# Operands of 64 and 96 rows filled up with zero rows to 128

### What does this kernel compute?

```python
U = (mu @ W_dec + b_dec).reshape(B, IN_DIM + 1, K)          # K = 30
param = einsum('bik,kj->bij', U, V)                         # weight and bias
x = x + einsum('bsd,bde->bse', x, param[:, :-1, :]) + param[:, -1, :][:, None, :]

h = ln(x, pw_g[pathway_ids], pw_b[pathway_ids])
h = ln(h, cp_g[compartment_ids], cp_b[compartment_ids])     # 5 classes
t = ln(x, tm_g[time_steps], tm_b[time_steps])               # 5 classes
s = ln(x, ms_g[scale_type], ms_b[scale_type])               # 3 classes
m, n, r = (x + mlp_ln(state, ...)[:, None, :] for three small state vectors)
cat = concatenate([w[0] * h, w[1] * t, w[2] * m, w[3] * n, w[4] * r, w[5] * s])
y = ln(silu(cat @ int_W1 + int_b1) @ int_W2 + int_b2, int_g, int_be)
out = x + y
```

### What was edited?

Tiles that held 64 or 96 rows get 128, and the matmuls that read them take all 128 rows on the side that is summed over. The rows that are new hold zeros: `cpb_raw` and `tab` are zeroed whole as before, over more rows; `Vraw` gets one memset of its last 32 rows; the last 64 rows of `OHr` are a copy of zeroed rows of `tab`; `int_b2` comes with zero rows from the host. Two waits are added. The other operand (`stk`, `sel`) has 128 rows already.

```diff
-        OHr = sb("OHr", [2 * Q, NTOK], F32R)
+        OHr = sb("OHr", [P, NTOK], F32R)
...
-        Vst = sb("Vst", [3 * Q, D], F32R)
-        b2_rows = sb_at(at_vst, "b2_rows", [2 * Q, D], F32R)
+        Vst = sb("Vst", [P, D], F32R)
+        b2_rows = sb_at(at_vst, "b2_rows", [P, D], F32R)
...
-        tab = sb_at(at_x0, "tab", [2 * Q, 3 * D])
+        tab = sb_at(at_x0, "tab", [P, 3 * D])
...
-        tabr = sb("tabr", [2 * Q, 3 * D], F32R)
+        tabr = sb("tabr", [P, 3 * D], F32R)
...
-        b2_raw = sb_at(at_tabr + 2 * ROW, "b2_raw", [2 * Q, D])
-        cpb = sb("cpb", [2 * Q, D], F32R)
+        b2_raw = sb_at(at_tabr + 2 * ROW, "b2_raw", [P, D])
+        cpb = sb("cpb", [P, D], F32R)
...
-        Vraw = sb_at(at_pw, "Vraw", [3 * Q, D])
+        Vraw = sb_at(at_pw, "Vraw", [P, D])
...
-        cpb_raw = sb_at(at_pw + 3 * ROW, "cpb_raw", [2 * Q, D])
+        cpb_raw = sb_at(at_pw + 3 * ROW, "cpb_raw", [P, D])
...
-        selr = sb_at(at_pw + 2 * ROW, "selr", [2 * Q, 2, P], F32R)
+        selr = sb_at(at_pw + 2 * ROW, "selr", [P, 2, P], F32R)
...
             act.wait_ge(V_in, 64)
+            act.wait_ge(idx_zeroed, 2)
...
+            pe.wait_ge(tab_zeroed, 2)
             pe.wait_ge(ohr_ready, 1)
             pe.wait_ge(tabr_ready, 2)
             gain(0)
...
-                nc.tensor.matmul(claim(f"XV{t}")[:, :], stk[0:3 * Q, t * P:(t + 1) * P], Vst[:, :], start=True,
+                nc.tensor.matmul(claim(f"XV{t}")[:, :], stk[:, t * P:(t + 1) * P], Vst[:, :], start=True,
                                  stop=True).then_inc(job_ready, 1)
...
                 pe.wait_ge(b2_ready, 1)
...
-                    nc.tensor.matmul(dst[:, at], stk[0:2 * Q, t * P:(t + 1) * P], b2_rows[:, at], start=True, stop=False)
+                    nc.tensor.matmul(dst[:, at], stk[:, t * P:(t + 1) * P], b2_rows[:, at], start=True, stop=False)
...
                     product(dst[:, at], lambda v, c: zop[:, t % 2, v, c, :], W2[:, :, :, at], False, True,
...
             nc.vector.memset(tab[:, :], 0.0).then_inc(tab_zeroed, 1)
+            nc.vector.memset(Vraw[3 * Q:P, :], 0.0).then_inc(idx_zeroed, 1)
...
+            v.wait_ge(tab_zeroed, 1)
+            nc.vector.tensor_copy(OHr[2 * Q:P, :], tab[2 * Q:P, 0:NTOK]).then_inc(tab_zeroed, 1)
             v.wait_ge(idx_in, 32)
-            nc.vector.tensor_scalar(OHr[:, :], idx_oh[0:2 * Q, :], inq[0:2 * Q, :], None, ALU.is_equal).then_inc(ohr_ready, 1)
+            nc.vector.tensor_scalar(OHr[0:2 * Q, :], idx_oh[0:2 * Q, :], inq[0:2 * Q, :], None, ALU.is_equal).then_inc(ohr_ready, 1)
...
             v.wait_ge(sel_in, 16)
-            nc.vector.tensor_copy(selr[:, :, :], sel[0:2 * Q, :, :]).then_inc(selr_ready, 1)
+            nc.vector.tensor_copy(selr[:, :, :], sel[:, :, :]).then_inc(selr_ready, 1)
...
-        "int_b2": put(2 * Q, D, (RANK, 0, L1["int_b2"][None]), (Q + RANK, 0, L1["int_b2"][None])),
+        "int_b2": put(P, D, (RANK, 0, L1["int_b2"][None]), (Q + RANK, 0, L1["int_b2"][None])),
```

### What does the profiler show before the change?

The page is one execution under the profiler, slowest core; times in us unless marked ns, Lnnn a source line. Parts: engine busy times, 40 slices in busy tenths (PEclk is TensorE's granted clock), DMA queues, the critical chain, the costliest instruction groups (busy, mean ns, idle before and its releaser), DMA issues.

```text
span 155.4 us, 1926 instructions; the slowest of 8 cores (148.7 to 155.4 us)
## 1 busy us (share of the span) xinstructions
PE 134.7 (87%) x650; PEld 83.1 (53%) x650; DVE 83.6 (54%) x151; ACT 55.7 (36%) x87; POOL 61.8 (40%) x74
## 2 busy tenths in 40 slices
PE   6805999998999999999698969599999959999960
PEld 3202476455356654828534647387537247677750
DVE  5016976299250100052999595894257463456883
ACT  3014400663254321064531592485319311424100
POOL 4000940042141221039374782584401699602551
PEclk9995579999999999999999999857999986999998
DMA  4999999999999999845999999999810000000033
GB/s 124 149 190 382 358 332 330 328 342 332 343 328 329 342 324 320 249 122 151 299 281 276 317 344 345 337 333 331 189 57 0 0 0 0 2 4 0 28 123 119
DMA packets 8257, 34.05 MB, mean 219 GB/s; under 512 B 1604, under 2 KB 2124, under 8 KB 7480
## 3 DMA queue, kind: packets, MB, share of 16 engines
q1 hardware_dynamic: 7132, 31.53, 65.0%
q0 software_dynamic: 576, 2.10, 4.3%
q10 hardware_dynamic: 540, 0.31, 0.7%
HBM read 32.80 MB, written 1.05 MB: 218 GB/s over the span
## 4 chain that ended last, share of the span: by engine, by line
PE 60%; DMA 17%; DVE 10%; SPq 4%; issue 3%; ACT 2%; POOL 1%; DVEq 1%; POOLq 0%
PE bank L604 19%; DMA x<-in_x 12%; PE bank L677 8%; DMA tab<-in_tab 5%; PE bank L646 5%; PE bank L647 4%; PE bank L648 4%; PE bank L627 4%; SPq L274 4%; PE bank L635 2%; PE bank L834 2%; PE bank L832 2%; PE bank L869 2%; PE bank L793 2%; DVE h L1244 2%
## 5 line engine op out<-in xcount | busy, mean ns | idle before, releaser
L998 POOL TENSOR_TENSOR ops<-tt,ops 128x512 fp32r<-128x512 f32 x8 | 13.4, 1680 | 43.0 <-ACT ops L421 43.0
L604 PE MATMUL bank<-W,xop 128*128 128x512 f32 x48 | 14.8, 462 | 1.6 <-DVE W L1277 1.6
L677 PE MATMUL bank<-ring,csta 128*32 128x480 f32 x128 | 14.9, 573 | 0.0
L646 PE MATMUL bank<-W,ops 128*128 128x512 f32 x32 | 13.9, 436 | 0.0
L604 PEld LDWEIGHTS bank<-W,xop 128*128 128x128 f32 x48 | 10.4, 225 | 5.2 <-DVE W L1277 2.4
L627 PE MATMUL bank<-hidT 128*128 128x384 f32 x16 | 11.3, 877 | 1.5 <-POOL hidT L950 1.5
L647 PE MATMUL bank<-W,ops 128*128 128x512 f32 x32 | 12.6, 394 | 0.0
L648 PE MATMUL bank<-W,ops 128*128 128x512 f32 x32 | 12.5, 390 | 0.0
L604 PE MATMUL bank<-W,zop 128*128 128x512 f32 (+1 forms) x60 | 12.5, 357 | 0.0
L1182 DVE TENSOR_TENSOR Ust<-Uf,cstb 128x120 f32<-128x120 f32 x4 | 1.7, 422 | 18.1 <-DMA cstb<-in_cstb 14.3
L967 POOL TENSOR_SCALAR ve<-mv 128x1 f32<-128x1 f32 x12 | 3.4, 287 | 20.1 <-DVE mv L1218 18.3
(11 more groups left out here) (162 smaller groups left out, 253.3 us busy)
## 6 DMA issues: line engine op xcount, KB each, us to landing
ring<-in_W_dec SPq DMA_DIRECT2D x15, 960.0 KB, 10.9
mnr<-in_mnr SPq DMA_DIRECT2D x4, 768.0 KB, 6.9
xT<-in_xT SPq DMA_DIRECT2D x2, 512.0 KB, 7.3
raw<-in_W1T SPq DMA_DIRECT2D x2, 512.0 KB, 9.8
raw<-in_W1S SPq DMA_DIRECT2D x1, 1024.0 KB, 11.4
x<-in_x SPq DMA_DIRECT2D x4, 256.0 KB, 12.6
ring<-in_W1H SPq DMA_DIRECT2D x1, 1024.0 KB, 20.6
ring<-in_mlp_W SPq DMA_DIRECT2D x1, 1024.0 KB, 23.0
```

Of the source, the lines that this page charges most:

```text
L604: last = nc.tensor.matmul(dst[:, :], op(a, c), w[:, b, c, :], start=start and n == 0, stop=stop and n == len(order) - 1)
L646: nc.tensor.matmul(TS[t][:, :], part_of[HI], W1[:, blk, HI, c, :], start=(u == 0), stop=False)
L677: last = nc.tensor.matmul(UB[m % 2][c * Q:(c + 1) * Q, 0:BANK], cond[:, k, :], piece(j)[:, c, :], start=(k == 0), stop=(k == 1))
L998: nc.gpsimd.tensor_tensor(ops[:, u % 4, LO, :], tt[:, u % 2, :], ops[:, u % 4, HI, :].bitcast(F32), ALU.subtract).then_inc(op_lo, 1)
```

### How long did it take before?

| | |
|---|---|
| median of 3 runs | 159.28 us (155.83 to 160.14) |
| profiled execution, its own time | 157.23 us |
| its span on the slowest core (core 5) | 155.4 us (cores: 148.7 to 155.4) |
| busy: TensorE / its weight loads | 134.7 us (87%) / 83.1 us (53%) |
| busy: VectorE / ScalarE / GpSimd | 83.6 / 55.7 / 61.8 us |
| chain that ended last: PE / DMA / DVE | 60% / 17% / 10% of the span |
| mean granted TensorE clock, cores | 0.930 to 0.973 |
| moved by DMA | 34.05 MB, mean 219 GB/s |

### Did it help?

Run time went down by 2.7%.

The kernel after takes 151.18 us, median of 4 runs (150.80 to 151.66); the kernel before, timed beside it, 157.56 us (154.29 to 160.14, 4 runs). In some executions cores of one die show a lower granted clock and the time is longer (`gains_64`: 0.895 and 0.888 on cores 2 and 3, and 154.8 us, in one run, 153.4 to 153.5 us in the other three), and the ratio leaves these out. It is 0.9727 with a 95% interval of 0.9669 to 0.9786, and so stands for about 155.4 us before and 4.2 us (3.3 to 5.1) saved, not for the difference of the two medians. The profiled execution after took 150.84 us. On two other chips the medians of the kernel before were 155.97 us (13 runs) and 155.82 us (7 runs).

The account below looks back on a forecast made before the run. TensorE's instruction stream was taken to bound three stretches (13-30, 36-70, 99-150 us), with a wait for x0's load until 95.9 us. Savings of 2.0, 1.4 and 1.3, together 4.7 us, from 157.23 gave 152.6 us, between 149.8 and 156.4.

Parts of the forecast that it names:

- The added rows: All filled-up operands: no TensorE time counted; added VectorE work falls into idle time, wider copies last as long as before.
- Each short matmul between full ones costs 0.4 us, 0.2 on each side: Output stage and early gains: one 64-row matmul between 128-row ones costs about 0.4 us, itself and the product behind.
- strongest objection: At the short matmuls: the following operand's kind causes the dip, time stays about 157 us; chance of within 2%: 0.26.
- The output stage gives 2.0 us, all on the chain: End of the kernel: filling up five b2 matmuls saves 2.0 us, all on the chain.
- The cp_b groups give 1.4 us: Four groups of cp_b products behind the transposes of h: 0.2 to 0.4 us saved each, 1.4 in all.
- The front saves 2.3 us, of which 1.3 counts because of the loads: Gains and masks: about 1.5 us plus 0.8; part may be lost as the decoder's pieces arrive with little to spare.
- 18.80 us wait for x0: Between front and rest, until 95.9 us, the chain waits for x0's load; the front's saving moves that load's issue.
- The sum: Whole kernel: savings in output stage, cp_b groups and front together 4.7 us, from the profiled 157.23 us.
- XV matmuls: Inside the wait for x0: filling them up gives nothing.
- gains 4 to 7: In the front: only another 0.8 us saved, as on one side they still meet the decoder's 32-column matmuls.

Follow-up runs that it names:

- gains_64: The kernel after with gains, masks and CP matmuls reading rows 0 to 63 again; ratio to before 0.9867 (0.9806 to 0.9928), median 153.50 us of 4 runs.

### Why was the prediction right, and which terms were mis-sized?

The kernel became 2.7% faster, about 4.2 us of 155.4, and the main cause is the overlap of the weight loads. Where a matmul over 64 rows stood between matmuls over 128, neither its own weights nor those of the next matmul were loaded ahead, behind the matmul that was still running: both loads started only with their own matmuls, and each such change of the row count cost 0.2 us. The stretch from the first b2 matmul to the last product of the kernel shows it; it took 14.7 us before and 13.05 after. With a second 64-row b2 matmul placed directly beside the first it took 15.57 us, with the same one placed among the products 17.54 us, and in the kernel after, with 128 rows in that place, 13.96 us. The change gives all these operands 128 rows, and the full row count itself costs nothing: a 512-column matmul takes 0.23 us either way.

- *The added rows.* The prediction's sum counts no TensorE time for them. No row of the trace before shows that; it was the author's estimate, and it held: a b2 matmul of 512 columns took 0.23 us over 64 rows, behind another over 64 (L891 with the two side by side), and 0.23 over 128 (L892 after), and the load of a gain's weights took 0.18 us with 64 rows and 0.19 with 128. What the row count changes is the start of the loads: in the kernel after, loads over the same 128 rows and 128 columns started 0.23 us ahead of their own matmul (22.63 and 22.86 us), as did a load over 64 rows behind a matmul over the same 64 (138.11 and 138.34), while in the kernel before a load over 64 rows behind a matmul over 128 started together with its own (both 23.93).
- *Each short matmul between full ones costs 0.4 us, 0.2 on each side.* Right, and shown by the two orders of the same instructions: the five pairs of b2 matmuls cost 2.0 us more apart than side by side, 0.4 each. The prediction's strongest objection, that the dip comes from the kind of operand that follows, falls, since with 128 rows the same second b2 matmul among the products cost only its columns (13.96 us against 13.05).
- *The output stage gives 2.0 us, all on the chain.* The prediction gave each of the five b2 matmuls 0.4 us and let all of it reach the end. This step failed in size. TensorE saved 1.85 us (14.70 to 13.05 us and 0.2 just ahead), but 0.8 us came back behind it, where the last product to the end grew from 5.3 to 6.1 us, so about 1.05 us were left. The prediction took the last stretch of TensorE for the end of the path. Before, VectorE waited for the last product, which ended at 150.40 us, and took its statistics (`bn_last`) at 150.42, as the chain before shows:

```profile
148.76 1.64 PE bank L604 x12
150.42 0.44 DVE bn_last L1293
```

  Afterwards it is behind. These are its instructions in the timeline of the kernel after (start, us), with no idle time between them:

```profile
141.41 0.75 DVE L1309 SCALAR_TENSOR_TENSOR o<-bank,mv,gbc 128x512 f32<-128x512 f32 x1
142.07 0.42 DVE L1298 BATCH_NORM_STATS2 bn_last<-bank 128x6 f32<-128x256 f32 x1
142.44 1.70 DVE L1317 SCALAR_TENSOR_TENSOR x<-o,rs,x 128x512 f32<-128x512 f32 x1
144.06 0.42 DVE L1298 BATCH_NORM_STATS2 bn_last<-bank 128x6 f32<-128x256 f32 x1
```

  The last product began at 142.9 us with a recorded length of 0.28 us, but its statistics began only at 144.06, behind the work of tile 2. With only the b2 rows filled up the same 0.8 us appeared, so it belongs to this stage and not to the rest of the change. That kernel as a whole took 0.9986 of the time before (0.9920 to 1.0052), so the 1.05 us rest on the stages and not on the whole time.
- *The cp_b groups give 1.4 us.* These are the short matmuls that add the cp_b rows behind the transposes of h. Somewhat too much: with cp_b alone put back to 64 rows, 1.1 us returned in its stages.
- *The front saves 2.3 us, of which 1.3 counts because of the loads.* The front is the gains and the masks, and in the run that put it back also the CP matmuls. Right in kind, with the size open. From gain 0 to gain 7 the kernel after is 2.55 us faster than before, and the stage behind it, to the last sum with x0, is 0.8 us slower; over the seven kernels that have all of the front at 64 rows or all of it at 128 it is 2.3 and 0.6. With the front alone put back to 64 rows the ratio to before rose from 0.973 to 0.987, 2.2 us with an uncertainty of 1.3, while its stages gave back 0.8 us. So between 1 and 2 us of the front arrive. Where part of the gain goes shows on the load of the tables with the decoder's bias (`cstb`), which stands last behind the pieces of `W_dec`. The mean start of its issue moved from 56.9 to 53.7 us, but VectorE could begin with it at 66.4 before and 66.2 after, since it took 12.5 us to land in place of 9.5. That the pieces ahead of it in the queue are the reason was not tried. This is its row in the chain after:

```profile
55.55 11.29 DMA cstb<-in_cstb
66.87 2.28 DVE Ust L1187
```

  The chain goes through this load on two of the eight cores before (3 and 7) and on five after (0, 1, 2, 5 and 6). On the others it goes through TensorE's last pieces of U and the loads issued behind them, which began at 69.4 to 70.9 us before and at 68.3 to 68.5 after, so there the gain arrives. The 18.80 us wait for x0, which the prediction put between the front and the rest, is on the chain of core 5 alone, the slowest one before.
- *The sum.* Predicted were 4.7 us from 157.23 (that is 152.5, not quite the 152.6 stated); the ratio gives 4.2. The predicted time lay 1.4 us above the 151.18 measured, because the one profiled execution that it started from lies 1.8 us above the 155.4 that the ratio implies; the medians of the kernel before on the other two chips were 155.97 and 155.82 us. The saving itself was put 0.5 us too high. The parts measured one by one, 1.05 (b2), 1.1 (cp_b) and 1 to 2 us (front), make 3.2 to 4.2 us. The XV matmuls, and what is left in the stages of h (about 0.35 of 1.65 us on clean cores), were not tried alone. That 4.7 and 4.2 lie so near although the b2 term was almost twice too large is in part luck.

### What carries over to other kernels?

In a dense stream on TensorE, look at where each weight load starts, not only at how long a matmul is: here each load that started together with its own matmul cost about 0.2 us. If an operand has fewer rows than its neighbours, fill it up with zero rows, or put the short matmuls side by side, so that the row count changes as seldom as possible. Then ask what the faster stretch runs into: here the stage of the loads took back a quarter to a third of the gain in front (0.6 of 2.3 us, 0.8 of 2.55), and VectorE almost half of the one at the end (0.8 of 1.85).

### What had not been expected

A change of the number of columns seems to cost the same here, 0.2 us. The prediction had allowed for it in the gains 4 to 7, but no term of it says that filling up the CP matmuls gains nothing. The CP matmul stands among decoder matmuls of 128 rows and 32 columns (128*32), and took 0.42 us before and 0.42 after, although it has 128 rows now. Likewise the gain behind decoder matmuls still takes 0.43 us, only the product behind it fell from 0.43 to 0.23. The chain after:

```profile
38.20 0.94 PE bank L678 x8
39.15 0.42 PE bank L693
39.57 0.94 PE bank L678 x8
40.51 0.43 PE bank L636
40.94 0.23 PE bank L647
```

The weights of this gain, though now 128 rows, load only together with their matmul:

```profile
40.44 0.19 PEld L636 LDWEIGHTS bank<-OHr,tabr 128*128 128x128 f32 x1 [0.79 <-issue]
40.44 0.50 PE L636 MATMUL bank<-OHr,tabr 128*128 128x512 f32 x1
```

Filling up rows took away the 0.2 us only where the row count had changed. That the 32 columns are the reason, and that 128 columns for the decoder would bring the other half, was not tried.
